# Expert routing with three fewer VectorE instructions per chunk in a state-space and expert block

## What was changed

The constant matrix that gave the place in the tile (ones above the diagonal) is replaced by one with -1 where the other token is not earlier. Its product with the one-hot choice is the place minus the tile's count, so that one add to the running sums of the counts gives the row. The first free rows lie in the first column of a buffer `carry` that has the counts' shape and holds zeros elsewhere; a single add of the counts in PSUM and `carry` replaces the copy and the small add. The last reduction writes whole numbers itself.

```diff
@@ -146,7 +146,8 @@
         ident_f = sb("ident_f", [P, P], F32)
         ident_b = sb("ident_b", [P, P], BF16)
         ident_pair = sb("ident_pair", [P, BLK, 2], BF16)
-        earlier = sb("earlier", [P, P], BF16)
+
+        not_earlier = sb("not_earlier", [P, P], BF16)
         ones_b = sb("ones_b", [P, P], BF16)
         ones_f = sb("ones_f", [P, EXPERTS], F32)
         tile_no = sb("tile_no", [P, SORTED], F32)
@@ -210,9 +211,10 @@
         total = sb("total", [P, TT], F32)
         first = sb("first", [P, TT, EXPERTS], BF16)
         counts = sb("counts", [P, EXPERTS, TT], F32)
-        slot_f = sb("slot_f", [P, TT], F32)
         slot_i = sb("slot_i", [P, TT], I32)
-        next_row = sb("next_row", [P, EXPERTS], F32)
+
+        carry = sb("carry", [P, EXPERTS, TT], F32)
+        next_row = carry[:, :, 0]
         number = sb("number", [P, TT], F32)
 
 
@@ -377,7 +379,7 @@
             return {"xT": s_hT, "proj": s_proj, "bT": s_bT}[kind], 2 * j + n[0] + 1
 
         block = ctx.enter_context(nc.Block())
-        N_WEIGHTS, N_CONST, LINKS = 10, 21, 15
+        N_WEIGHTS, N_CONST, LINKS = 10, 23, 12
 
 
         @block.sync
@@ -524,20 +526,24 @@
                       allow_small_or_imprecise_dtypes=True).then_inc(s_const, 1)
             pool.iota(number[:, :], pattern=[[P, TT]], base=0, channel_multiplier=1,
                       allow_small_or_imprecise_dtypes=True).then_inc(s_const, 1)
-            for start in (region, next_row):
-                pool.iota(start[:, :], pattern=[[RUN, EXPERTS]], base=0, channel_multiplier=0,
+            pool.memset(carry[:, :, :], 0.0).then_inc(s_const, 1)
+            pool.memset(not_earlier[:, :], -1.0).then_inc(s_const, 1)
+            for start in (region[:, :], ):
+                pool.iota(start, pattern=[[RUN, EXPERTS]], base=0, channel_multiplier=0,
                           allow_small_or_imprecise_dtypes=True).then_inc(s_const, 1)
             pool.memset(same_run[:, :, :], 1.0).then_inc(s_const, 1)
-            pool.wait_ge(s_const, 13)
+            pool.wait_ge(s_const, 14)
+            pool.iota(next_row, pattern=[[RUN, EXPERTS]], base=0, channel_multiplier=0,
+                      allow_small_or_imprecise_dtypes=True).then_inc(s_const, 1)
             pool.affine_select(out=ident_f[:, :], in_=ident_f[:, :], compare_op=ALU.not_equal, fill=1.0, base=0,
                                pattern=[[-1, P]], channel_multiplier=1).then_inc(s_const, 1)
             pool.affine_select(out=ident_pair[:, :, :], in_=ident_pair[:, :, :], compare_op=ALU.not_equal, fill=1.0,
                                base=0, pattern=[[-1, BLK], [0, 2]], channel_multiplier=1).then_inc(s_const, 1)
 
-            pool.affine_select(out=earlier[:, :], in_=ones_b[:, :], compare_op=ALU.is_gt, fill=0.0, base=0,
-                               pattern=[[1, P]], channel_multiplier=-1).then_inc(s_const, 1)
+            pool.affine_select(out=not_earlier[:, :], in_=not_earlier[:, :], compare_op=ALU.is_ge, fill=0.0, base=0,
+                               pattern=[[-1, P]], channel_multiplier=1).then_inc(s_const, 1)
             for n in range(1, P // BLK):
-                pool.wait_ge(s_const, 15 + n)
+                pool.wait_ge(s_const, 17 + n)
                 pool.affine_select(out=ident_pair[:, :, :], in_=ident_pair[:, :, :], compare_op=ALU.not_equal, fill=1.0,
                                    base=-n * BLK, pattern=[[-1, BLK], [0, 2]], channel_multiplier=1).then_inc(s_const, 1)
             pool.tensor_copy(ident_b[:, :], ident_f[:, :]).then_inc(s_const, 1)
@@ -1042,22 +1048,21 @@
                 if k == 3:
                     for name in ("rank0", "rank1"):
                         dve.wait_ge(s_full[banks.bank(name)], banks.full(name))
-                    in_tile, of_tile = (side[:, banks.bank(name), 0:TT * EXPERTS].rearrange("p (t e) -> p t e", e=EXPERTS)
-                                        for name in ("rank0", "rank1"))
-                    link(c, 10, dve.tensor_copy(counts[:, :, :], of_tile.rearrange("p t e -> p e t")))
-                    link(c, 11, dve.tensor_tensor(counts[:, :, 0], counts[:, :, 0], next_row[:, :], ALU.add))
+
+                    left, of_tile = (side[:, banks.bank(name), 0:TT * EXPERTS].rearrange("p (t e) -> p t e", e=EXPERTS)
+                                     for name in ("rank0", "rank1"))
+                    link(c, 10, dve.tensor_tensor(counts[:, :, :], of_tile.rearrange("p t e -> p e t"), carry[:, :, :],
+                                                 ALU.add))
                     flat = counts[:, :, :].rearrange("p e t -> p (e t)")
-                    link(c, 12, dve.tensor_tensor_scan(flat, same_run[:, :, :].rearrange("p e t -> p (e t)"), flat, 0.0,
+                    link(c, 11, dve.tensor_tensor_scan(flat, same_run[:, :, :].rearrange("p e t -> p (e t)"), flat, 0.0,
                                                        ALU.mult, ALU.add))
-                    dve.tensor_copy(next_row[:, :], counts[:, :, TT - 1]).then_inc(s_next, 1)
-                    link(c, 13, dve.tensor_tensor(slot_t[:, :, :], counts[:, :, :].rearrange("p e t -> p t e"), of_tile,
-                                                  ALU.subtract))
-                    dve.tensor_tensor(slot_t[:, :, :], slot_t[:, :, :], in_tile, ALU.add).then_inc(s_placed, 1)
+                    dve.tensor_copy(next_row, counts[:, :, TT - 1]).then_inc(s_next, 1)
+                    dve.tensor_tensor(slot_t[:, :, :], counts[:, :, :].rearrange("p e t -> p t e"), left, ALU.add
+                                      ).then_inc(s_placed, 1)
                     dve.wait_ge(s_placed, c + 1)
-                    link(c, 14, dve.tensor_tensor(slot_t[:, :, :], slot_t[:, :, :], first[:, :, :], ALU.mult))
-                    link(c, 15, dve.tensor_reduce(slot_f[:, :], slot_t[:, :, :], AX.X, ALU.add))
-
-                    dve.tensor_copy(slot_i[:, :], slot_f[:, :]).then_inc(s_slot, 1)
+                    link(c, 12, dve.tensor_tensor(slot_t[:, :, :], slot_t[:, :, :], first[:, :, :], ALU.mult))
+                    with nc.allow_low_precision(reason="rows are whole numbers below 2 ** 24"):
+                        dve.tensor_reduce(slot_i[:, :], slot_t[:, :, :], AX.X, ALU.add).then_inc(s_slot, 1)
 
             def scans(i, k):
 
@@ -1115,8 +1120,8 @@
                 dve.wait_ge(s_table, tables[0])
 
             dve.wait_ge(s_next, CHUNKS)
-            dve.tensor_copy(pad_i[:, :], next_row[:, :]).then_inc(s_ends, 1)
-            step(dve.tensor_tensor(end_of[:, :], next_row[:, :], region[:, :], ALU.subtract))
+            dve.tensor_copy(pad_i[:, :], next_row).then_inc(s_ends, 1)
+            step(dve.tensor_tensor(end_of[:, :], next_row, region[:, :], ALU.subtract))
             step(dve.tensor_tensor(below, tile_at[:, :].unsqueeze(1).to_broadcast([P, EXPERTS, TILES]),
                                    end_of[:, :].unsqueeze(2).to_broadcast([P, EXPERTS, TILES]), ALU.is_lt))
             step(dve.tensor_reduce(tiles_of[:, :], below, AX.X, ALU.add))
@@ -1386,7 +1391,7 @@
                     if part == 2 and route:
                         pe.wait_ge(s_hot, i - 1)
                         hot = first[:, :, :].rearrange("p t e -> p (t e)")
-                        for name, ones in (("rank0", earlier), ("rank1", ones_b)):
+                        for name, ones in (("rank0", not_earlier), ("rank1", ones_b)):
                             dst = claim(banks, name, i, i + 1, i - 1)
                             pe.matmul(dst[:, 0:TT * EXPERTS], ones[:, :], hot, start=True, stop=True
                                       ).then_inc(s_full[banks.bank(name)], 1)
```

## The computation

```
h = layernorm(x) * (1 + ca) + sa
x_in, z = split(bf16(h) @ in_proj_w.T)
u = silu(causal_conv(x_in, 4 taps) + conv_b)
dt_raw, B, C = split(u @ x_proj_w.T)
delta = softplus(dt_raw @ dt_proj_w.T + dt_proj_b)
for t: state = exp(delta_t * A) * state + (delta_t * u_t) * B_t    # 16 states, 256 channels
       y_t = sum(state * C_t)
x = x + ga * ((y + u * D_skip) * silu(z)) @ out_proj_w.T
h = layernorm(x) * (1 + cb) + sb
probs = softmax(h @ router_w.T);  expert = argmax(probs)           # 8 experts
x = x + gb * (relu(h @ fc[expert]) ** 2 @ proj[expert].T)
```

## Baseline

| what | value |
|---|---|
| time, median of 3 | 1069.81 us (1069.79 to 1070.85) |
| profiled execution: its own time / its span | 1070.26 us / 1068.5 us |
| VectorE (DVE) busy | 955.8 us, 89% |
| TensorE (PE) busy | 734.4 us, 69% |
| GpSimd (POOL) busy | 676.7 us, 63% |
| ScalarE (ACT) busy | 614.2 us, 57% |
| chain that ended last, share of VectorE | 59% |
| routing step of the change, begins (8 times) | 260.9 us first, 890.3 us last |

### One profiled run, no edit

The page is one execution under the profiler, slowest core; times in us unless marked ns, Lnnn a source line. Parts: engine busy times, 40 slices in busy tenths (PEclk is TensorE's granted clock), DMA queues, the critical chain, the costliest instruction groups (busy, mean ns, idle before and its releaser), DMA issues.

```text
span 1068.5 us, 25214 instructions
## 1 busy us (share of the span) xinstructions
PE 734.4 (69%) x9124; PEld 639.7 (60%) x9124; DVE 955.8 (89%) x1525; ACT 614.2 (57%) x813; POOL 676.7 (63%) x289
## 2 busy tenths in 40 slices
PE   3457577676867677667667776777666732799995
PEld 1246466465746556555556566656565621799995
DVE  2499999999999999999999999999999964588885
ACT  4778587757776677657676757576643210233431
POOL 1067676666886687668666866786678343266665
PEclk9779879988888898989786977888887865799998
DMA  2400220042124112411240143114201626454542
GB/s 66 160 17 6 100 85 21 22 139 65 51 64 147 45 50 77 151 55 40 86 154 28 47 118 114 36 47 138 85 23 50 206 75 203 112 137 130 136 134 65
DMA packets 79614, 93.17 MB, mean 87 GB/s; under 512 B 8144, under 2 KB 64800, under 8 KB 79520
## 3 DMA queue, kind: packets, MB, share of 16 engines
q1 hardware_dynamic: 73120, 74.44, 23.6%
q0 software_dynamic: 6400, 17.34, 4.5%
HBM read 66.79 MB, written 20.77 MB: 82 GB/s over the span
## 4 chain that ended last, share of the span: by engine, by line
DVE 59%; issue 14%; PE 14%; DMA 3%; SPq 3%; ACT 3%; DVEq 2%; POOL 2%; POOLq 0%; ACTq 0%
DVE h L1073 42%; PE y L1362 3%; PE drive L1423 3%; PE y L1436 3%; DVE stat L886 2%; DVE late_w L897 2%; DVE e_dt L910 1%; DVE h L990 1%; POOL sorted_d L547 1%; DMA h<-mod_rows_d 1%; DMA decay<-sorted_d 1%; DVE du_parts L932 1%; DVE dt L915 1%; SPq L475 1%; DVE e_dt L973 1%
## 5 line engine op out<-in xcount | busy, mean ns | idle before, releaser
L599 POOL TENSOR_TENSOR h<-h,c_rep 128x2048 f32<-128x2048 f32 x125 | 510.2, 4082 | 278.5 <-DVE h L1073 80.3
L1073 DVE TENSOR_TENSOR_SCAN h<-decay,drive 128x512 f32<-128x512 f32 x512 | 580.3, 1197 | 10.4 <-PE drive L1343 8.1
L660 ACT ACTIVATE decay<-dt,a_neg 128x1024 f32<-128x1024 bf16 x256 | 278.9, 1144 | 82.5 <-DVE h L1073 82.1
L1362 PE MATMUL y<-ident_f,h 128*128 128x128 f32 x2048 | 320.1, 323 | 0.8 <-DVE h L1079 0.5
L1362 PEld LDWEIGHTS y<-ident_f,h 128*128 128x128 f32 x2048 | 295.9, 171 | 12.3 <-issue 5.2
L1343 PE MATMUL drive<-late_w,duT 64*128 64x64 bf16 x4096 | 109.8, 201 | 211.3 <-DVE h L1073 204.8
L1343 PEld LDWEIGHTS drive<-late_w,duT 64*128 64x128 bf16 x4096 | 81.9, 101 | 254.3 <-DVE h L1073 217.1
L621 POOL DMA_INDIRECT out<-h2T,ids x72 | 90.1, 1251 | 66.1 <-DVE h2T L1173 49.3
L547 POOL DMA_INDIRECT sorted_d<-h,slot_i x64 | 66.7, 1042 | 39.8 <-DMA h<-mod_rows_d 17.1
L847 ACT ACTIVATE u<-drive 128x512 f32<-128x512 f32 x72 | 43.0, 597 | 84.5 <-PE drive L1423 84.5
L1423 PE MATMUL drive<-decay,c_rep 128*128 128x128 f32 x576 | 69.1, 279 | 0.7 <-ACT decay L838 0.7
(11 more groups left out here) (149 smaller groups left out, 825.6 us busy)
## 6 DMA issues: line engine op xcount, KB each, us to landing
c_rep<-c_rows_d SPq DMA_DIRECT2D x64, 512.0 KB, 6.2
decay<-sorted_d SPq DMA_DIRECT2D x72, 128.0 KB
decay<-sorted_d SPq DMA_DIRECT2D x72, 64.5 KB
x_sb<-x_in SPq DMA_DIRECT2D x9, 512.0 KB, 4.0
x<-x_in SPq DMA_DIRECT2D x8, 512.0 KB, 6.1
h<-x SPq DMA_DIRECT2D x8, 512.0 KB, 3.9
h<-mod_rows_d SPq DMA_DIRECT2D x16, 256.0 KB, 11.8
late_w<-w_fc_in SPq DMA_DIRECT2D x8, 256.0 KB, 5.6
```

Of the source, the lines that this page charges most:

```text
L599: pool.tensor_tensor(hk, hk, c_rep[:, pair, :, :], ALU.mult).then_inc(s_hc, 1)
L660: last = act.activation(decay[:, DECAY_SLOT[k], s, :], dt[:, half, :], ACT.Exp, scale=a_neg[:, half, 2 * pair + s:2 * pair + s + 1])
L1073: last = dve.tensor_tensor_scan(h[:, k % H_RING, s, t0], decay[:, DECAY_SLOT[k], s, t0], pairs[:, :, s], 0.0, ALU.mult, ALU.add)
L1362: last = pe.matmul(y[:, b, q * P:(q + 1) * P], h[:, k % H_RING, s, t0:t0 + P], ident_f[:, :], start=first and q == 0, stop=final and q == ...
```

## Timing with the edit

The kernel needs nearly the same time, 0.26% less.

The changed kernel takes 1067.61 us (median of 10 runs, 1066.2 to 1068.94) against 1069.88 us before in the same session, 2.3 us less between the medians; the ratio is 0.9974, 95% interval 0.9965 to 0.9983. Its profiled execution took 1068.94 us, with a span of 1066.8 us, the longest of the ten. Run again in another session the same kernel took 1065.16 us against 1068.85 us, 3.7 us less, a ratio of 0.9963 (0.9950 to 0.9975).

A forecast was written before the change was run, and what follows sets the result against it. The prediction took VectorE, running scans almost without a gap, to bound the kernel from 45 to 856 us. Seven chunks times 0.64 us net is 4.5 us, so 1069.8 us becomes 1065.3 us, range 1063.2 to 1068.0 us.

The forecast's parts named there:

- Where the time would come off: VectorE's queue between scans: time removed there shortens the span one for one, 0.64 us a chunk, seven chunks counting.
- The rival cause: Rival in the experiments: slots ready earlier release GpSimd sooner; with three late instructions, scans' stage 795 us; no chance given.
- The size of a chunk's gain: VectorE's routing of each chunk: 0.56 us of instructions plus 0.12 us of gaps, less 0.04 us, net 0.64 us.
- the 0.04 us: Plain copy out of PSUM (0.22 us) becomes an add of PSUM and SBUF, priced at 0.26 us: 0.04 us more.
- The seventh chunk's gain: Routed at 859 us, its last cast on the chain that ended last, ahead of the scatters: counts too, 0.64 us.
- The eighth chunk: Done at 892.4 us while its scatters wait for another DMA until 894.07: brings nothing.
- The step that failed: From the seven chunks to the end: seven times 0.64, 4.5 us, comes off 1069.8 us in full.
- the two new constants: At the start: GpSimd writes them before 8.4 us, while VectorE still waits for its weights.
- the strongest other side: Scans begin 0.64 us earlier but wait for drive products or GpSimd's multiplications; time stays 1069.8 us; within 0.2% given 0.11.

## Review

### Why the prediction was right, and where a step missed

The forecast was 1065.3 us, in a range of 1063.2 to 1068.0 us: 4.5 us faster. The two sessions measured 2.3 us (ratio 0.9974, 0.9965 to 0.9983) and 3.7 us (0.9963, 0.9950 to 0.9975). The time of the first, 1067.61 us, lies 0.4 us inside the slow end of the range. Where the time would come off was forecast rightly; that the total stayed inside after losses that were not forecast is luck of the range's width and of a gain a little larger than the sum.

**Main cause: VectorE has three instructions less between two scans, and their time comes off the scans' stage in full.** Over three traces of kernels with the old routing the stage from the first to the last scan took 799.5 to 800.1 us, over three with the new routing 794.9 to 796.4 us: 4.3 us less on the mean. The routing steps between scans themselves shrank by 4.27 us in all, 0.71 us for each of the six chunks routed there. Two kernels that differ only by nine more small VectorE instructions per routing, 2.00 us, differ by 12.2 us in that stage; six times 2.00 is 12.0. In those two kernels the instructions stood behind the write of the slots, so that GpSimd was released as early as in the changed kernel. The rival cause, that earlier slots help GpSimd, would have left the stage as short as it was; with three such instructions it took 822.6 us.

**The size of a chunk's gain was put a little low.** The sum was 0.56 us of instructions and 0.12 us of gaps, less 0.04 us for the copy that becomes an add. The timelines gave 0.71 us. The add with a source in SBUF took 218 ns at the median, the same as the copy, so the 0.04 us do not exist, and the gaps came to 0.15 us. The scans ran from 53.1 to 853.9 us, not from 45 to 856 us, which changes nothing in the sum.

**The seventh chunk's gain was right.** From the last scan to its slots it took 8.80 us in every kernel with the old routing and 8.14 us in every one with the new: 0.66 us, and they stand on the chain that ended last. Scans and seventh chunk together are 4.95 us, more than was forecast. The eighth chunk brought nothing, as forecast: its scatters began at 892.08 us, 5.4 us behind its slots, when a DMA had landed.

**The step that failed was that nothing else would move.** The prediction let the seven chunks' sum reach the end unchanged, and found the two new constants harmless since GpSimd writes them long before VectorE starts. In the two traces of each kernel the span fell by 3.2 us on the mean, while scans and seventh chunk give 4.8 us in the same four. Two losses stand against it:

- The scatters of the seventh chunk, on the chain, took 10.5 us from slots to last issue instead of 9.8 us. With the change's two constants written by VectorE instead of GpSimd they took 9.8 us again. The loss has two parts. In all five traces of kernels with two more memsets on GpSimd the first scatter began 1.14 us behind its slots, in the three without 0.81 us: 0.33 us that go with two instructions at the start, some 850 us earlier. In four of the five an instruction load of 8 KB on queue q14 began within 0.02 us of that scatter, in the fifth 0.22 us behind it, and in the three others over 1.2 us behind it. That the load makes the delay is likely but was not tried. The other 0.4 us is the second scatter, which in the changed kernel's two traces, 0.33 us later than it would have been, began inside a VectorE add with both inputs in SBUF and took 1.35 us instead of 0.97 us. The kernel before with two more memsets had no such collision there and lost 0.3 us.
- The experts' part took 155.6 to 157.1 us in the three traces of the changed routing and 154.7 to 154.9 us in the three of the old one. Of this about 0.9 us is one wait: TensorE reads the sorted rows in 18 groups of four tiles, and waited 0.87 to 1.20 us for those of the fifth instead of at most 0.29 us. In every trace of the new routing, five in all, an instruction load on queue q8 fell within 3 us behind the start of these rows' loads, and in every trace of the old one over 4 us behind. Two extra GpSimd memsets in the old kernel did not move it, and moving them out of the new one did not move it back. It goes with some other part of the change. Which one, which engine the load serves, and whether the load makes the wait or only comes with it stays open. Over all groups behind the first, TensorE's waits for sorted rows came to 1.1 to 2.0 us with the old routing and 1.9 to 3.4 us with the new. TensorE's clock does not tell the two apart: granted over this part was 0.95 of full speed in every one of these traces but the longest (157.1 us), which had 0.96. The rest of the longer experts' part stays open.

The Trainium skill ("Runtime: NRT & Kernel Launch", section "Instruction fetch mechanics") states that each engine's sequencer fetches its program in blocks of 16 KiB on a DMA queue of its own while it runs. The packet of 0.02 MB on q8 agrees with that size; the packets on q14, 19 with 0.15 MB in all, are smaller.

**The start, and chance.** The first scan began at 53.9 us in the first trace of the changed kernel and at 52.4 us in its second, with 53.1 and 53.7 us before. In the first of these traces TensorE's sixteen convolution matmuls ahead of it took 5.69 us instead of 5.18 us; but they took 5.82 us in the second trace of the kernel before and 4.70 us in the second of the changed one, so this does not go with the change. The stage between the last scatter and the first sorted rows also varies by up to 2.4 us from trace to trace (40.2 to 42.6 us), whatever the kernel. Such differences may be why the gain came out as 2.3 us in one session and 3.7 us in the other; that was not taken apart.

**Where the strongest other side stood.** It was that the scans would begin earlier only to wait for TensorE. VectorE's idle time ahead of them was 10.4 us before and 10.9 us after, so no such wait arose.

### What to carry to other kernels

Where one engine runs a long stage without gaps, small instructions on it are worth their duration plus their gap, once for each time they pass, and a sum over rows of the timeline held to a tenth of a microsecond a chunk here (0.64 against 0.71 us). Constants and instruction counts elsewhere can give part of it back in later stages, so read each stage of both traces before crediting the whole difference to the edit. In a kernel like this a tiny copy on VectorE should stand ahead of the signal that starts a long GpSimd operation, not behind it.

### What was not expected of the hardware

A VectorE copy of 128x8 elements that started 0.2 us after a GpSimd multiplication with both inputs in SBUF took 3.91 us instead of 0.17 us, and ended with it. The scans, which read one input from PSUM, were not held: all 512 took 1.18 to 1.22 us while GpSimd multiplied beside them. The Trainium skill ("SBUF — State Buffer", section "Who interferes with whom") states that copies that enter a two-port mode and GpSimd take the same port pair as an exclusive lock, for the whole instruction; the trace agrees, with 268.74 us for the end of the copy against 268.71 us for the end of the multiplication. The removed cast and the small copies of this routing always stood ahead of the release of GpSimd by the slots, and took 0.17 us each.

Two more memsets of GpSimd at the start of the program put the seventh chunk's first scatter, some 850 us later, 1.14 us after its slots instead of 0.81 us, in five traces of kernels that had them against three of kernels that had not.

GpSimd's scatters were held by VectorE in turn. In the eight traces 19 of them began inside the add `x<-x,e_dt`, which takes 0.69 us and has both inputs in SBUF, with over 0.15 us of it left. They took 1.02 to 1.48 us instead of 0.97 us, and each ended 0.84 to 0.89 us behind that add. The four that began with under 0.07 us of it left took 0.97 us.
